# Stage loads two blocks sooner, and a written-out order for VectorE and ScalarE around seven block products

## The chip, the cores and the metric

The kernel runs on the 8 cores of one Trainium2 chip. Each core takes 4 of the 32 batches and all of the weights; the cores do not talk to each other. The metric is the device time in microseconds (us) of the slowest core.

## What is computed

```python
def cond(x, embedding, W0, b0, W1, b1, W2, b2, weight, bias_k):
    h = gelu(embedding @ W0 + b0); h = gelu(h @ W1 + b1)
    att = softmax(h @ W2 + b2)                      # (32, 8)
    agg_w = einsum('bk,koi->boi', att, weight)      # a 128x128 mix per batch
    agg_b = att @ bias_k
    return einsum('boi,bih->boh', agg_w, x) + agg_b[:, :, None]

def ffn(x):                                         # x: (32, 128, 2048)
    base = einsum('bsd,od->bso', x, W_base) + b_base
    weights = sparsemax(einsum('bsd,ed->bse', x, W_router) + b_router)
    h = einsum('bsd,edr->bser', x, lora_A)
    return base + einsum('bser,bse,ero->bso', h, weights, lora_B)

result = x + ffn(cond(x))
```

The kernel computes U = x W first (W holds lora_A, the router and W_base side by side, 2184 columns) and applies the 128x128 mix of each batch to U. The bias agg_b then meets the column sums of W, which VectorE adds up from the same weight tiles ("the bias term's sums": `acc`, `acc_pair`, folded into `wsum`, spread over the partitions by GpSimd).

## The kernel before, in words

Every fp32 operand is split into a rounded high part (`hi`, made by ScalarE, helper line L546) and the rest (`lo`, made by VectorE, L693), and each product is three matmuls: hi·hi (L1139), hi·lo or lo·hi (L1140), and L1141. So a weight tile costs one ScalarE and one VectorE pass, and one more VectorE pass for the sums.

W is cut into five column blocks of widths 392, 512, 256, 512, 512. The contraction over 2048 runs in 16 chunks of 128 rows, which come in pairs ("pair i" is two chunks; the ring of weight tiles holds 8 pairs, so the load of pair i waits until TensorE has used pair i-8, L419). Blocks 0 to 2 (pairs 0 to 23) are plain. For blocks 3 and 4, the first 8 chunks are computed for both blocks and all batches with seven products in place of eight (a Strassen-like scheme over the halves of the contraction, the blocks and the batches). They are named ONE, FIVE, SIX, THREE, SEVEN, FOUR, TWO, in the order in which TensorE takes them, and are pairs 24 to 37, two for each product; a product has 24 matmuls of 512 columns. The other 8 chunks of both blocks are plain again: pairs 38 to 41 for block 3 and 42 to 45 for block 4.

The seven products need made operands:

- weight sums: FIVE (pairs 26, 27) and SEVEN (32, 33) add a staged quarter of W to a landed one (`add_staged`, L750); SIX and THREE add the pair two before (`add_before`, L756).
- four x operands: `make_a(0)` to `make_a(3)` (L777, L780, L783, L787 with L789), split like all others (`hi_a`, `lo_a`). They go to FIVE, SIX, SEVEN and FOUR. `make_a(3)` needs the quarter that `load_a(3)` brings (L454, tile `xe_raw`).
- the staged quarters go through two buffers: `stage(0)` is `w_first`, `stage(1)` is a part of `res`. Buffer 1 takes in turn an x quarter (`make_a(0)`), a W quarter (pair 27) and an x quarter (`make_a(2)`); buffer 0 takes the W quarters of pairs 26, 32 and 33.
- joins: `join_two`, `join_lower`, `join_seven`, `join_right`, `join_upper` (L862 to L883) add or subtract products in PSUM and in two kept tiles. TensorE starts block 3's plain part only after the fifth, `join_upper` (L1308, `joined` at 5).

Each engine works through its own queue in order. All loads are issued by SyncE (SP) in the order of the pairs, and a wait in SP's program holds every load behind it. In VectorE's program a loop over steps `t` calls `prepare(i)` for the pairs up to `t + 5` and then does what hangs on step t (outputs `finish`, `add_bias`, joins); ScalarE has a loop of the same shape. So the order around the products follows from the distance of 5 pairs and the step at which a thing is hung:

```python
for t in range(PAIRS, WHOLE + TAIL_PAIRS):
    while i < upto(t):
        i += 1
        prepare(i)
    ...
    if t == of_product(TWO, 0):
        join_upper()
```

By this order `join_upper` comes behind the sums and splits of pairs 38 to 41 and behind `add_bias(3)`. `load_seven` and `load_five` do not exist yet; their loads are L437 and L440 to L443. After product ONE TensorE multiplies block 2's U by the mix (`output(2, 0)`, `output(2, 1)`), for which VectorE has to make `u_lo` (`lo_u(2, ...)`).

Of the kernel before, what the change touches and what calls it, by code (L numbers as in the profile page):

```python
# [39 lines left out]
PLAIN = 3  # L40
# [91 lines left out]
LAST_MIX_AT = {(0, 4): 0, (0, 5): 1, (0, 6): 2, (0, 7): 3}  # L132
# [7 lines left out]
def build(nc, x_t, x_rows, w_tiles, lora_b, b_base, b_router, weight, bias_k, b2, cond_pack, out):  # L140
    with ExitStack() as ctx:
# [112 lines left out]
        stage_in = [sem(f"stage_in{s}") for s in range(2)]  # L254
# [133 lines left out]
        def _(sp):  # L388
# [33 lines left out]
            def load_stage(k, src):  # L422

                if k == 0:
                    sp.wait_ge(mix_split, 1)
                if k == 1:
                    sp.wait_ge(wsum_added, sums_of(2 * PAIRS + 1))
                if k == 2:
                    sp.wait_ge(a_added, 1)
                if k == 3:  # L430
                    sp.wait_ge(sum_made, made_by(of_product(FIVE, 0)))
                if k == 4:
                    sp.wait_ge(sum_made, made_by(of_product(FIVE, 1)))
                if k == 5:
                    sp.wait_ge(sum_made, made_by(of_product(SEVEN, 0)))
                if k % 2:
                    sp.dma_start(w_first[:, :, :], src).then_inc(stage_in[0], 16)  # L437
                elif k == 2:
                    for j in range(2):
                        sp.dma_start(stage(1)[:, 2 * j:2 * j + 2, :],  # L440
                                     src[:, j, :].rearrange("p (h n) -> p h n", n=MH)).then_inc(stage_in[1], 16)
                else:
                    sp.dma_start(stage(1), src).then_inc(stage_in[1], 16)  # L443
# [38 lines left out]
            for i in range(PAIRS + 1, NP):  # L482
# [61 lines left out]
        def _(act):  # L544
# [40 lines left out]
            def prepare(i):  # L585
                if i < FIRST:
                    hi_w(unit(2 * i))
                    return
                hi_late(i)
                if i == A1_AT + 1:  # L590
                    hi_a(0)
                if i == A2_AT + 1:
                    hi_a(1)
                if i == A3_AT:
                    hi_a(2)
                if i == A4_AT:
                    hi_a(3)

# [56 lines left out]
            for t in range(PAIRS, WHOLE + TAIL_PAIRS):  # L655
                n, j = t // PAIRS, t % PAIRS
                while i < upto(t):
                    i += 1
                    prepare(i)
                if j == 0 and n <= PLAIN:  # L660
                    hi_u(n - 1, 0)
                    hi_u(n - 1, 2)
# [6 lines left out]
                for b in range(BATCH):  # L669
                    if n < PLAIN and j == min((MIX0_AT if n == 1 else MIX_AT)[b] // 2 + 1, PAIRS - 1):  # L670
                        store(n - 1, b)
                if t == of_product(FIVE, 0):
                    keep(0, SET[LAST], 0, ONE)
                if t == of_product(SIX, 0):
                    keep(1, SET[LAST], 1, FIVE)
                    store(PLAIN - 1, 0)
                    store(PLAIN - 1, 1)
                if t == of_product(THREE, 0):
                    store(PLAIN - 1, 2)
                    store(PLAIN - 1, 3)  # L680
                if t == of_product(FOUR, 0):
                    act.wait_ge(joined, 3)
                    copy(kept(0), quad(SET[LAST - 1], 1)).then_inc(q_copied, 1)
# [7 lines left out]
        def _(dve):  # L691
# [50 lines left out]
            def staged(k):  # L742
                s = 1 - k % 2
                dve.wait_ge(stage_in[s], ((1, 3, 4) if s else (1, 2, 3))[k // 2] * 16)
                return stage(s)

            def add_staged(i, k):
                landed(i)
                tile = halves(pair_raw(i))
                nc.vector.tensor_tensor(out=tile, in0=tile, in1=staged(k), op=ALU.add).then_inc(sum_made, 1)  # L750
# [22 lines left out]
            def make_a(k):  # L773
                raw, _, _ = a_item(k)
                dve.wait_ge(a_in[k], 16)
                if k == 0:
                    nc.vector.tensor_tensor(out=raw, in0=raw, in1=staged(0), op=ALU.subtract).then_inc(a_added, 1)  # L777
# [4 lines left out]
                if k == 2:  # L782
                    nc.vector.tensor_tensor(out=raw, in0=raw, in1=staged(4), op=ALU.subtract).then_inc(a_added, 1)  # L783
# [7 lines left out]
            def prepare(i):  # L791
                if i < FIRST:
                    add_pair(i)
                    lo_w(unit(2 * i))
                    return
                p, j = (i - FIRST) // HP, (i - FIRST) % HP
                if i >= WHOLE:
                    landed(i)
                    j = i - WHOLE
                    if j < TAIL_PAIRS:  # L800
                        add_late(acc_pair, HP - 1 + j, acc_pair[:, :, :], pair_raw(i), pair_added)
                        if j == TAIL_PAIRS - 1:
                            fold(acc_pair, HP + j, LAST - 1, pair_added)
                    else:
                        j -= TAIL_PAIRS
                        add_late(acc, 2 * HP - 1 + j, acc[:, :, :], pair_raw(i), last_added)
                        if j == TAIL_PAIRS - 1:
                            fold(acc, 2 * HP + j, LAST, last_added)
                    lo_late(i)
                    return  # L810
                if i == A1_AT:
                    make_a(0)
                if p == ONE and j == HP - 1:
# [5 lines left out]
                if p == FIVE:  # L819
                    add_staged(i, 1 + j)  # L820
                    if j == 0:
                        make_a(1)
                    if j == HP - 1:
                        dve.wait_ge(hwt_split, 1)
                        dve.wait_ge(sum_made, made_by(i))
                        add_late(acc_pair, 0, pair_raw(i - 1), pair_raw(i), pair_added)
                        lo_a(0)
                if p == SIX:
                    add_before(i)
                    lo_late(i - HP)  # L830
                    if j == HP - 1:
                        lo_a(1)
                if p == THREE:
                    add_before(i)
                    lo_late(i - HP)
                if p == SEVEN:
# [540 lines left out]
```

## Time and profile before

| | us |
|---|---|
| median of 3 runs (242.75 to 243.8) | 243.74 |
| the profiled execution's own time | 241.31 |
| its span, slowest core (core 3) | 239.2 |
| spans of the 8 cores | 236.1 to 239.2 |
| TensorE busy in the span | 215.1 (90%) |
| VectorE busy | 179.1 (75%) |
| ScalarE busy | 82.3 (34%) |
| GpSimd busy | 19.0 (8%) |
| bytes read from HBM | 37.44 MB, mean 174 GB/s |

The busy shares are averages over the span. The 2.1 us between the span and the profiled execution's time lie outside the first and the last instruction. TensorE's granted clock is 2.4 GHz nearly everywhere; the trace lists the few stretches at 1.2 GHz.

### The profile page before, as it was taken

The numbers are of one execution on the slowest core, as the hardware profiler recorded it, in microseconds if no ns is written. First come the engines' busy times: TensorE is split into PE (matmuls) and PEld (weight loads), VectorE is DVE, ScalarE is ACT, GpSimd is POOL, SyncE is SP. The second block draws the span as 40 slices with busy tenths as digits, with TensorE's granted clock in tenths as the row PEclk, the third lists the DMA queues.
The fourth block names the chain that finished last, engine by engine and source line by source line (L and its number), as shares of the span: only waits on it lengthen the run. The fifth ranks groups of instructions, "written<-read, shape, count | busy, mean of one in ns | idle before, by whom it ended". The sixth has DMA issues, their size and how long they took to land.

```text
span 239.2 us, 2790 instructions; the slowest of 8 cores (236.1 to 239.2 us)
## 1 busy us (share of the span) xinstructions
PE 215.1 (90%) x1079; PEld 187.1 (78%) x1079; DVE 179.1 (75%) x225; ACT 82.3 (34%) x122; POOL 19.0 (8%) x20
## 2 busy tenths in 40 slices
PE   8998999999999999999965995999109999999993
PEld 7897999988888889999945884888008888888882
DVE  4478989799999799676679966999899700858213
ACT  4468589981114014131323517530460000211011
POOL 0010005000006000300000000000033330000000
PEclk9999999999999999999997999999957999999999
DMA  4999999935941757899999379749700000031102
GB/s 128 270 312 323 315 265 274 309 127 140 264 125 44 167 187 181 224 230 259 253 306 317 123 162 317 238 136 408 235 0 0 0 0 0 3 132 44 64 24 88
DMA packets 24606, 41.80 MB, mean 175 GB/s; under 512 B 2834, under 2 KB 12690, under 8 KB 24338
## 3 DMA queue, kind: packets, MB, share of 16 engines
q1 hardware_dynamic: 22866, 39.54, 55.1%
q10 hardware_dynamic: 1728, 2.10, 3.6%
q8 instruction: 8, 0.13, 0.2%
q14 instruction: 4, 0.03, 0.1%
HBM read 37.44 MB, written 4.19 MB: 174 GB/s over the span
## 4 chain that ended last, share of the span: by engine, by line
PE 59%; DMA 15%; DVE 14%; issue 5%; SPq 4%; ACT 1%; DVEq 0%
PE ps L1139 20%; PE ps L1141 19%; PE ps L1140 19%; DMA w_raw<-in_w_tiles 5%; DMA xe_raw<-in_x_t 4%; DVE w_lo L693 4%; DMA res<-in_w_tiles 3%; DMA out<-res 3%; DVE acc_pair L766 2%; SPq L390 1%; SPq L470 1%; DVE w_raw L756 1%; DVE res L1010 1%; DVE res L1025 1%; DVE res L1033 1%
## 5 line engine op out<-in xcount | busy, mean ns | idle before, releaser
L1139 PE MATMUL ps<-w_hi,x_hi 128*128 128x512 f32 (+2 forms) x278 | 100.1, 360 | 13.6 <-DVE ps L883 11.0
L1141 PE MATMUL ps<-w_hi,x_lo 128*128 128x512 f32 (+2 forms) x278 | 99.3, 357 | 0.0
L1140 PE MATMUL ps<-w_lo,x_hi 128*128 128x512 f32 (+2 forms) x278 | 99.3, 357 | 0.0
L1139 PEld LDWEIGHTS ps<-w_hi,x_hi 128*128 128x128 f32 x278 | 52.8, 190 | 20.9 <-DVE ps L883 11.4
L1141 PEld LDWEIGHTS ps<-w_hi,x_lo 128*128 128x128 f32 x278 | 52.7, 190 | 6.6
L1140 PEld LDWEIGHTS ps<-w_lo,x_hi 128*128 128x128 f32 x278 | 52.9, 190 | 6.3
L546 ACT ACTIVATE w_hi<-w_raw 128x1024 fp32r<-128x1024 f32 (+2 forms) x40 | 37.4, 959 | 58.2 <-DVE w_raw L750 16.9
L693 DVE TENSOR_TENSOR w_lo<-w_raw,w_hi 128x1024 fp32r<-128x1024 f32 (+2 forms) x40 | 43.7, 1099 | 0.3 <-ACT w_hi L546 0.3
L540 POOL PARTITION_ALL_REDUCE wsum_bc<-wsum x5 | 17.7, 3548 | 162.4 <-DVE wsum L771 84.1
L693 DVE TENSOR_TENSOR u_lo<-ps,u_hi 128x512 fp32r<-128x512 f32 (+2 forms) x12 | 10.6, 912 | 23.8 <-ACT u_hi L546 23.8
L546 ACT ACTIVATE u_hi<-ps 128x512 fp32r<-128x512 f32 (+2 forms) x12 | 8.9, 772 | 56.3 <-PE ps L1141 56.3
L1033 DVE TENSOR_TENSOR res<-ps,res 128x512 f32<-128x512 f32 (+1 forms) x20 | 11.3, 581 | 11.5 <-PE ps L1141 11.4
L693 DVE TENSOR_TENSOR x_lo<-x_raw,x_hi 128x512 fp32r<-128x512 f32 (+1 forms) x14 | 14.3, 1025 | 5.7 <-ACT x_hi L546 5.6
L725 DVE TENSOR_TENSOR acc<-acc,w_raw 128x1024 f32<-128x1024 f32 (+2 forms) x16 | 15.2, 953 | 0.0
L546 ACT ACTIVATE x_hi<-x_raw 128x512 fp32r<-128x512 f32 (+1 forms) x13 | 10.7, 826 | 6.6 <-DMA x_raw<-in_x_t 6.5
L1025 DVE SCALAR_TENSOR_TENSOR res<-wsum_bc,mixb,res 128x512 f32<-128x512 f32 (+1 forms) x20 | 11.5, 637 | 0.0
L1139 PE MATMUL ps<-u_hi,mix_hi 128*128 128x512 f32 (+2 forms) x19 | 7.2, 380 | 4.8 <-DVE u_lo L693 4.8
L1010 DVE TENSOR_TENSOR res<-res,bias_bc 128x2048 f32<-128x2048 f32 (+1 forms) x5 | 9.3, 1858 | 0.0
L766 DVE TENSOR_TENSOR acc<-acc,w_raw 128x1024 f32<-128x1024 f32 x6 | 8.2, 1370 | 0.1
L1139 PEld LDWEIGHTS ps<-u_hi,mix_hi 128*128 128x128 f32 x19 | 3.8, 202 | 5.5 <-DVE u_lo L693 5.2
L630 ACT ACTIVATE res<-kern,att_bc 128x128 f32<-128x128 f32 x24 | 7.3, 387 | 0.0
L1140 PE MATMUL ps<-b_lo,hwt_hi 128*128 128x512 f32 (+1 forms) x20 | 7.2, 361 | 0.0
(123 smaller groups left out, 200.3 us busy)
## 6 DMA issues: line engine op xcount, KB each, us to landing
w_raw<-in_w_tiles SPq DMA_DIRECT2D x29, 512.0 KB, 7.9
x_raw<-in_x_t SPq DMA_DIRECT2D x6, 512.0 KB, 10.8
res<-in_x_rows SPq DMA_DIRECT2D x3, 1024.0 KB, 8.5
x_raw<-in_x_t SPq DMA_DIRECT2D x8, 256.0 KB, 7.4
out<-res SPq DMA_DIRECT2D x8, 256.0 KB, 2.4
w_raw<-in_w_tiles SPq DMA_DIRECT2D x7, 256.0 KB, 4.4
res<-in_w_tiles SPq DMA_DIRECT2D x8, 196.0 KB, 7.7
w_raw<-in_w_tiles SPq DMA_DIRECT2D x4, 392.0 KB, 12.1
```

The lines of the kernel that those rows point to most:

```text
L540: nc.gpsimd.partition_all_reduce(wsum_bc[:, n % 2, 0:WIDTH[n]], wsum[:, 0:WIDTH[n]], P, bass.bass_isa.ReduceOp.add).then_inc(wsum_ready, 1)
L546: return nc.scalar.activation(dst, src, ACT.Copy)
L630: nc.scalar.activation(product(k)[:, b * CH:(b + 1) * CH], kern[:, k, :], ACT.Copy, scale=att_bc[:, b * KERN + k:b * KERN + k + 1]).then_i ...
L693: return nc.vector.tensor_tensor(out=out, in0=a, in1=hi.bitcast(F32), op=ALU.subtract)
L725: nc.vector.tensor_tensor(out=total, in0=pair_raw(i - 1) if j == 1 else total, in1=pair_raw(i), op=ALU.add)\
L766: nc.vector.tensor_tensor(out=total[:, :, :], in0=a, in1=b, op=ALU.add).then_inc(done, 1)
L1010: nc.vector.tensor_tensor(out=rows, in0=rows, in1=cols, op=ALU.add).then_inc(res_biased, 1)
L1025: nc.vector.scalar_tensor_tensor(out=rows, in0=wsum_bc[:, n % 2, LEAD[n]:WIDTH[n]], scalar=mixb[:, b:b + 1], in1=rows, op0=ALU.mult, op1=A ...
L1033: nc.vector.tensor_tensor(out=rows, in0=ps[:, bank_set, b, LEAD[n]:WIDTH[n]], in1=rows, op=ALU.add)\
L1139: mm(dst, a_hi, m_hi, start=start, stop=False, skip_group_check=onto)
L1140: mm(dst, a_hi, m_lo, start=False, stop=False, skip_group_check=onto)
L1141: return mm(dst, a_lo, m_hi, start=False, stop=stop, skip_group_check=onto)
```

## The change

- Loads. A third staging buffer, `stage(2)` (the space of `acc_pair`, free until the sums of block 3 begin), takes the x quarter for `make_a(0)`. Both W quarters of FIVE are now loaded right after pair 20 (before: after pairs 26 and 27). SEVEN's first W quarter and the x quarter of `make_a(2)` are loaded right after pair 28 (before: after pairs 32 and 33), SEVEN's second right after `load_a(2)`. Each W quarter is two DMAs of 256 KB where it was mostly one of 512 KB.
- The waits in SP's program: after pair 28 SP waits for pair 27's sum, then issues three DMAs, then those of `res(3)` and pair 29. After pair 33 it waits for `make_a(2)` (before: for pair 32's sum).
- VectorE and ScalarE: the loops stop at pair 28, and the rest is written out line by line. `lo_a(1)` moves behind `lo_u(2, ...)`; `make_a(2)` and both `finish(2, 0..1)` move ahead of SEVEN's first sum; `make_a(3)` stays ahead of the split of pair 33; each join stands between the sums of pairs 36 to 40, and `join_upper` comes before pairs 40 and 41 and before `add_bias(3)`. ScalarE copies product FIVE (`keep(1)`) behind the split of pair 32, and no longer behind that of pair 33.
- TensorE: `output(3, b)` comes one chunk later; some flags without effect on the run.

```diff
-LAST_MIX_AT = {(0, 4): 0, (0, 5): 1, (0, 6): 2, (0, 7): 3}
+LAST_MIX_AT = {(0, 5): 0, (0, 6): 1, (0, 7): 2, (1, 0): 3}
...
+            if s == 2:
+                return halves(acc_pair[:, :, :])
...
+            def load_first_pair():
+                sp.wait_ge(hwt_split, 1)
+                sp.dma_start(stage(2), x_quarter(0, 1)).then_inc(stage_in[2], 16)
+
+            def load_rows(s, src):
+                for j in range(2):
+                    if s == 1:
+                        sp.dma_start(stage(1)[:, 2 * j:2 * j + 2, :], src[:, j, :].rearrange("p (h n) -> p h n", n=MH)).then_inc(stage_in[1], 16)
+                    else:
+                        sp.dma_start(w_first[:, j, :], src[:, j, :]).then_inc(stage_in[0], 16)
+
+            def load_five(j):
+                if j == 0:
+                    sp.wait_ge(wsum_added, sums_of(2 * PAIRS + 1))
+                else:
                     sp.wait_ge(mix_split, 1)
...
+                load_rows(j, w_quarter(1, LAST - 1, j))
+
+            def load_three_x():
+                sp.wait_ge(sum_made, made_by(of_product(FIVE, 1)))
+                sp.dma_start(stage(1), x_quarter(1, 1)).then_inc(stage_in[1], 16)
+
+            def load_seven(j):
+                if j == 0:
                     sp.wait_ge(sum_made, made_by(of_product(FIVE, 0)))
...
+                else:
+                    sp.wait_ge(a_added, 3)
+                load_rows(j, w_quarter(0, LAST - 1, j))
...
-                if i == FIRST - 3:
+                if i == FIRST - 4:
+                    load_five(1)
                     load_a(0, x_quarter(0, 0))
-                    load_stage(0, x_quarter(0, 1))
+                    load_first_pair()
+                    load_five(0)
                 if i == of_product(ONE, 1):
                     load_a(1, x_quarter(1, 1))
-                if i == of_product(FIVE, 0):
-                    load_stage(1, w_quarter(1, LAST - 1, 0))
-                if i == of_product(FIVE, 1):
-                    load_stage(2, w_quarter(1, LAST - 1, 1))
-                if i == of_product(SEVEN, 0):
-                    load_stage(3, w_quarter(0, LAST - 1, 0))
+                if i == of_product(SIX, 0):
+                    load_three_x()
+                    load_seven(0)
                 if i == of_product(SEVEN, 1):
                     load_a(2, x_quarter(0, 1))
-                    load_stage(4, x_quarter(1, 1))
-                    load_stage(5, w_quarter(0, LAST - 1, 1))
+                    load_seven(1)
...
+            hi_late(of_product(SIX, 1))
+            hi_u(PLAIN - 1, 0)
+            hi_u(PLAIN - 1, 2)
+            hi_late(of_product(THREE, 0))
+            hi_late(of_product(THREE, 1))
+            keep(0, SET[LAST], 0, ONE)
+            store(PLAIN - 1, 0)
+            store(PLAIN - 1, 1)
+            hi_a(2)
+            hi_late(of_product(SEVEN, 0))
+            keep(1, SET[LAST], 1, FIVE)
+            hi_late(of_product(SEVEN, 1))
...
+            add_before(of_product(SIX, 1))
+            lo_late(of_product(FIVE, 1))
+            lo_u(PLAIN - 1, 0)
+            lo_u(PLAIN - 1, 2)
+            add_agg(PLAIN - 1)
+            add_before(of_product(THREE, 0))
+            lo_late(of_product(SIX, 0))
+            lo_a(1)
+            add_before(of_product(THREE, 1))
+            lo_late(of_product(SIX, 1))
+            finish(PLAIN - 1, 0)
+            finish(PLAIN - 1, 1)
+            lo_late(of_product(THREE, 0))
+            make_a(2)
+            add_staged(of_product(SEVEN, 0), 4)
+            lo_late(of_product(THREE, 1))
+            lo_a(2)
+            finish(PLAIN - 1, 2)
+            finish(PLAIN - 1, 3)
+            lo_late(of_product(SEVEN, 0))
+            add_staged(of_product(SEVEN, 1), 5)
+            join_two()
+            make_a(3)
+            lo_late(of_product(SEVEN, 1))
+            lo_late(of_product(FOUR, 0))
+            lo_late(of_product(FOUR, 1))
+            lo_a(3)
+            join_lower()
+            for j in range(HP):
+                landed(of_product(TWO, j))
+                add_late(acc, 1 + j, acc[:, :, :], pair_raw(of_product(TWO, j)), last_added)
+                lo_late(of_product(TWO, j))
+            join_seven()
+            sum_whole(WHOLE)
+            join_right()
+            sum_whole(WHOLE + 1)
+            join_upper()
+            sum_whole(WHOLE + 2)
+            add_bias(LAST - 1)
+            sum_whole(WHOLE + 3)
+            for i in range(WHOLE + 4, NP):
+                sum_whole(i)
```

`sum_whole(i)` is the sum of a plain pair and its split: `add_late`, the fold after a block's last pair, `lo_late`.

## Rows read from the trace of the kernel before

**Rows 1.** TensorE in order of time, core 3: start, length, line, matmul [idle before]

```profile
128.31 0.58 PE L1139 MATMUL ps<-u_hi,mix_hi 128*128 128x256 f32 x1 [4.75 <-DVE u_lo L693]
...
138.05 0.40 PE L1139 MATMUL ps<-w_hi,x_hi 128*128 128x512 f32 x1
...
143.33 0.39 PE L1141 MATMUL ps<-w_hi,x_lo 128*128 128x512 f32 x1
146.29 0.50 PE L1139 MATMUL ps<-w_hi,x_hi 128*128 128x512 f32 x1 [2.58 <-ACT keep_five L546]
...
179.39 0.79 PE L1139 MATMUL ps<-w_hi,x_hi 128*128 128x512 f32 x1 [11.01 <-DVE ps L883]
```

**Rows 2.** Stretches: busy time of each engine, then PEclk (1 is full), DMA share, GB/s

```profile
114.00:120.00 6.00, 6.00 (x45) 5.63 (x44) 4.12 (x4) 2.01 (x2) 0.00 (x0) 1.00 0.94 254
...
126.00:132.00 6.00, 3.69 (x16) 3.56 (x17) 6.00 (x10) 1.84 (x4) 0.00 (x0) 0.72 1.00 316
...
144.00:150.00 6.00, 3.71 (x16) 3.09 (x17) 3.68 (x6) 4.25 (x5) 0.00 (x0) 1.00 0.96 311
...
174.00:180.00 6.00, 0.61 (x2) 0.51 (x3) 5.97 (x7) 3.28 (x4) 2.85 (x1) 0.50 0.00 0
...
180.00:200.00 20.00, 20.00 (x85) 16.44 (x84) 10.02 (x9) 0.00 (x0) 5.43 (x2) 0.94 0.00 0
```

**Rows 3.** VectorE in order of time, core 3, around the products

```profile
115.77 1.23 DVE L750 TENSOR_TENSOR w_raw<-w_raw,res 128x1024 f32<-128x1024 f32 x1 [3.04 <-DMA res<-in_w_tiles]
...
124.15 1.22 DVE L756 TENSOR_TENSOR w_raw<-w_raw 128x1024 f32<-128x1024 f32 x1 [1.28 <-DMA w_raw<-in_w_tiles]
...
136.02 1.22 DVE L750 TENSOR_TENSOR w_raw<-w_raw,w_first 128x1024 f32<-128x1024 f32 x1
137.16 0.75 DVE L1033 TENSOR_TENSOR res<-ps,res 128x256 f32<-128x256 f32 x2
...
138.95 1.22 DVE L783 TENSOR_TENSOR x_raw<-x_raw,res 128x1024 f32<-128x1024 f32 x1
142.07 1.23 DVE L750 TENSOR_TENSOR w_raw<-w_raw,w_first 128x1024 f32<-128x1024 f32 x1 [1.89 <-DMA w_first<-in_w_tiles]
...
149.77 1.23 DVE L787 TENSOR_TENSOR xe_raw<-xe_raw,x_hi 128x1024 f32<-128x1024 f32 x1 [1.38 <-DMA xe_raw<-in_x_t]
151.03 1.23 DVE L789 TENSOR_TENSOR xe_raw<-xe_raw,x_lo 128x1024 f32<-128x1024 f32 x1
...
155.57 2.29 DVE L1010 TENSOR_TENSOR res<-res,bias_bc 128x2048 f32<-128x2048 f32 x1
...
171.71 1.23 DVE L877 TENSOR_TENSOR ps<-ps,keep_five 128x1024 f32<-128x1024 f32 x1 [1.16 <-ACT keep_two L546]
...
178.11 1.23 DVE L883 TENSOR_TENSOR ps<-ps,keep_two 128x1024 f32<-128x1024 f32 x1
```

**Rows 4.** SyncE's queue in order of time, core 3: issues of loads

```profile
107.01 1.21 SPq L440 DMA_DIRECT2D res<-in_w_tiles  x2
...
137.27 0.37 SPq L437 DMA_DIRECT2D w_first<-in_w_tiles  x1
...
139.07 0.46 SPq L454 DMA_DIRECT2D xe_raw<-in_x_t  x1
```

**Rows 5.** DMA issues of short stretches: size, us to landing (113.2, 139 us core 3; 139 us core 2)

```profile
w_raw<-in_w_tiles SPq DMA_DIRECT2D x1, 512.0 KB, 10.9
...
xe_raw<-in_x_t SPq DMA_DIRECT2D x1, 512.0 KB, 10.7
...
xe_raw<-in_x_t SPq DMA_DIRECT2D x1, 512.0 KB, 8.2
```

**Rows 6.** A three-microsecond stretch of the same core, columns as in Rows 2

```profile
135.00:138.00 3.00, 3.00 (x20) 2.69 (x20) 3.00 (x5) 1.57 (x2) 0.00 (x0) 1.00 0.02 5
```

**Rows 7.** VectorE's and ScalarE's queues earlier, in block 1

```profile
77.78 0.68 DVE L725 TENSOR_TENSOR acc<-w_first,w_raw 128x512 f32<-128x512 f32 x1
...
85.07 0.63 ACT L546 ACTIVATE w_hi<-w_raw 128x512 fp32r<-128x512 f32 x1 [7.95 <-DVE res L1033]
```

More of the change, by code:

```diff
@@ L253, in build @@
         a_in = [sem(f"a_in{k}") for k in range(4)]
-        stage_in = [sem(f"stage_in{s}") for s in range(2)]
+        stage_in = [sem(f"stage_in{s}") for s in range(3)]
         a_added = sem("a_added")
@@ L654, in _ @@
             i = EARLY - 1
-            for t in range(PAIRS, WHOLE + TAIL_PAIRS):
+            for t in range(PAIRS, FIRST):
                 n, j = t // PAIRS, t % PAIRS
-                while i < upto(t):
+                while i < min(upto(t), FIRST - 1):
                     i += 1
-                    prepare(i)
-                if j == 0 and n <= PLAIN:
+                    hi_w(unit(2 * i))
+                if t == FIRST - 4:
+                    hi_a(0)
+                if upto(t) >= FIRST:
+                    hi_late(upto(t))
+                if upto(t) == of_product(FIVE, 0):
+                    hi_a(1)
+                if j == 0:
                     hi_u(n - 1, 0)
@@ L669, in _ @@
                 for b in range(BATCH):
-                    if n < PLAIN and j == min((MIX0_AT if n == 1 else MIX_AT)[b] // 2 + 1, PAIRS - 1):
+                    if j == min((MIX0_AT if n == 1 else MIX_AT)[b] // 2 + 1, PAIRS - 1):
                         store(n - 1, b)
[L672 to L683, printed above, removed]
+            hi_late(of_product(SIX, 1))
[10 more added lines that the diff above has]
+            hi_late(of_product(SEVEN, 1))
+            store(PLAIN - 1, 2)
+            store(PLAIN - 1, 3)
+            hi_late(of_product(FOUR, 0))
+            hi_late(of_product(FOUR, 1))
+            hi_a(3)
+            hi_late(of_product(TWO, 0))
+            hi_late(of_product(TWO, 1))
+            hi_late(WHOLE)
+            hi_late(WHOLE + 1)
+            act.wait_ge(joined, 3)
+            copy(kept(0), quad(SET[LAST - 1], 1)).then_inc(q_copied, 1)
+            for i in range(WHOLE + 2, NP):
+                hi_late(i)
             hi_u(LAST - 1, 0)
@@ L740, in lo_late, with add_staged @@
                 minus(lo, raw, hi).then_inc(w_split, 1)
[L742 to L747, printed above, removed]
+            def add_staged(i, count):
                 landed(i)
+                s = (i - FIRST) % HP
+                dve.wait_ge(stage_in[s], count * 16)
                 tile = halves(pair_raw(i))
-                nc.vector.tensor_tensor(out=tile, in0=tile, in1=staged(k), op=ALU.add).then_inc(sum_made, 1)
+                nc.vector.tensor_tensor(out=tile, in0=tile, in1=stage(s), op=ALU.add).then_inc(sum_made, 1)
             def add_before(i):
@@ L776, in make_a @@
                 if k == 0:
-                    nc.vector.tensor_tensor(out=raw, in0=raw, in1=staged(0), op=ALU.subtract).then_inc(a_added, 1)
+                    dve.wait_ge(stage_in[2], 16)
+                    nc.vector.tensor_tensor(out=raw, in0=raw, in1=stage(2), op=ALU.subtract).then_inc(a_added, 1)
                 if k == 1:
@@ L794, in prepare @@
                     lo_w(unit(2 * i))
[L795 to L811, printed above, removed]
+                if i == of_product(ONE, 0):
                     make_a(0)
-                if p == ONE and j == HP - 1:
+                if i == of_product(ONE, 1):
+                    landed(i - 1)
                     landed(i)
@@ L818, in prepare @@
                     lo_late(i)
[L819 to L828, printed above, removed]
+                if i == of_product(FIVE, 0):
+                    add_staged(i, 2)
+                    make_a(1)
@@ L829, in prepare @@
+                if i == of_product(FIVE, 1):
+                    add_staged(i, 2)
+                    lo_a(0)
+                    dve.wait_ge(sum_made, made_by(i))
+                    add_late(acc_pair, 0, pair_raw(i - 1), pair_raw(i), pair_added)
+                if i == of_product(SIX, 0):
                     add_before(i)
                     lo_late(i - HP)
[L831 to L835, printed above, removed]
@@ L1069, in _ @@
             i = EARLY - 1
-            for t in range(PAIRS, WHOLE + TAIL_PAIRS):
+            for t in range(PAIRS, FIRST):
                 n, j = t // PAIRS, t % PAIRS
@@ L1104, in _ @@
-                if t == of_product(THREE, 0):
-                    join_two()
-                if t == of_product(THREE, 1):
-                    add_bias(LAST - 1)
-                if t == of_product(SEVEN, 0):
-                    join_lower()
-                if t == of_product(FOUR, 0):
-                    join_seven()
-                    join_right()
-                if t == of_product(TWO, 0):
-                    join_upper()
+            add_before(of_product(SIX, 1))
+            lo_late(of_product(FIVE, 1))
```

94 lines of the change are left out of this document (24 added, 70 removed).

## The prediction

> **What bounds the kernel now.** I read TensorE's order of time first, to see where it stands still in a kernel in which it is busy 90% of the span. Through blocks 0 to 2 it never waits for long. Around the seven products it stands still three times: 4.75 us for `u_lo`, 2.58 us for ScalarE's copy of product FIVE, and 11.01 us for `join_upper` (L883) [rows 1]. That is 18.3 us. The stretches [rows 2] add a second price: after the first and the third stall the granted clock is at 1.2 GHz for a while (PEclk 0.72 in the stretch from 126, 0.50 in that from 174, and 0.94 over the 20 us from 180), after the 2.58 us stall it is not (1.00).
>
> What makes TensorE late is VectorE, then the loads. From pair 29's sum at 124.15 to the end of `join_upper` at 179.34 VectorE is the chain [rows 3]: a pass over 128x1024 starts 1.14 us after the one before (136.02 to 137.16), and it idles only for loads (1.89 us before 142.07, 1.38 before 149.77), for ScalarE's copies (1.16 before 171.71, among others). So an instruction taken out from ahead of `join_upper`, or an idle stretch of VectorE filled, brings the end forward one for one. In the stretch from 135 to 138 the DMA engines move 5 GB/s [rows 6]: SyncE is waiting there for pair 32's sum, and the load that `make_a(3)` needs is queued behind that wait.
>
> **The change part by part.**
>
> *FIVE's stage loads after pair 20.* VectorE's 3.04 us wait before pair 27's sum (115.77) goes [rows 3]. It alone gives nothing at the end, as VectorE waits once more for pair 29 at 124.15 (1.28 us). The price is in SyncE's queue: it now waits for pair 17's sum, which ends at 78.5, before it loads pair 21. With two issues of 1.21 us [rows 4] in between pair 21 goes out near 79.7, and a quarter of twice its size was used 4.8 us after its issue (137.27 to 142.07), so it lands by 85. ScalarE takes its next weight tile at 85.07 [rows 7]: hidden, 0. If the cover fails, it costs what it is late, a microsecond or two, in a stretch where TensorE does not wait.
>
> *Pair 29's landing.* Before, pair 29 lands 10.9 us after its issue [rows 5] and is summed at once, at 124.15 [rows 3], so it was issued at 113.2. Now SyncE first waits for pair 27's sum. VectorE is free for it at 115.77 - 3.04 = 112.7 at the latest, so the wait ends between 112.9 and 113.9; then come one x quarter, two W halves (1.21 us again), `res(3)`, and pair 29 at about 115. Ahead of it stand 2.0 MB newly issued and itself 0.5 MB, but the 1 MB of FIVE's quarters that clogged the queues at 101 to 115 has gone; at the 254 to 316 GB/s of rows 2, 2.5 MB and some 0.3 MB left of pair 28 take 9 to 11 us from 113. That is 122.0 to 125.0. I take no change, 124.15: as many bytes stand ahead of it as before. Bounds for the range: 2 us earlier, 3 us later.
>
> *`lo_a(1)` behind `lo_u(2)`.* One pass of 1.14 us leaves the path to TensorE's restart; ScalarE's two passes (split of pair 29, `hi_u`) then decide, so about 0.6 us of it is kept, and TensorE restarts near 127.7. It hangs on VectorE afterwards, so this is worth 0 at the end.
>
> *From pair 29 to `make_a(2)`.* Before, pair 32's sum ends 137.24 - 124.15 = 13.1 us after pair 29's starts. Now `make_a(2)` stands in its place (same size), with `finish(2, 0..1)` ahead of it, 0.75 us in the row, 0.67 in the queue, and a wait of 0.4 for `hi_u`: 14.2 us, so 138.3. This is a loss of 1.1 us.
>
> *The load for `make_a(3)`.* SyncE's wait after pair 33 is now for `make_a(2)`. Before, the first issue at 137.27 to the landing of the x quarter at 149.75 (139.07 + 10.7 [rows 4, 5]) took 12.5 us, with 1.5 MB ahead of it. Now the same bytes stand ahead, in one issue more, and two issues of 1.21 us replace one of 0.37 (a spacing of 0.4): +0.7. Landing: 138.3 + 12.5 + 0.7 = 151.5, that is 1.75 us later than before. Bounds: core 2 has 8.2 in place of 10.7 for the same issue [rows 5], so -2.5; on the other side +2, a contention like that of pair 29's 10.9.
>
> The Trainium skill, "DMA: Bandwidth & Descriptors", section "Anatomy of one DMA — SWDGE (gpsimd) path", gives every DMA a fixed cost of about 2.0 us (measured on GpSimd's path) and would have loads batched, which speaks against halving the quarters; were it paid in series here, the landing would be at 153.5 and the time 2.0 us longer. The two halves of the 107.01 issue show it only in part, since loads in flight overlap.
>
> *While VectorE waits.* By my count it has `add_staged(32)`, three splits, `finish` twice, `add_staged(33)` and `join_two` behind `make_a(2)`, 7.5 us plus some waiting for the quarter (142.07 - 137.27 = 4.8 us from issue to use before [rows 3, 4]): it is done by 146.8 and idles 4.7 us until 151.5. The split of pair 33 is behind `make_a(3)`, so TensorE, which has SEVEN's first half done at about 151.6, stands still until 151.5 + 2.4 + 1.14 = 155.0. That is a new stall of some 3.5 us where there was none. It costs nothing by itself: TensorE has spare time, next step. The old 2.58 us stall goes, because the copy of FIVE comes behind pair 32's split (near 141) and is needed at 143.
>
> *From `make_a(3)` to `join_upper`.* `make_a(3)` takes 2.4 us (149.77 to 151.03, plus 1.14) [rows 3]. Behind it stand three splits, `lo_a(3)`, `join_lower`, two sums and two splits (36, 37), `join_seven`, sum and split of 38, `join_right`, sum and split of 39, `join_upper`: 16 passes of 1.135 = 18.2. With the last pass's tail that is 20.65 us, where before it was 179.34 - 149.77 = 29.6 us. (178.11 plus 1.23 is 179.34.) The difference reconciles: what leaves the stretch is `add_bias(3)` 2.2, sums, splits and fold of pairs 40 and 41 5.2, `join_two` 1.14, and ScalarE's wait of 1.16 (two passes cover it now); the split of pair 33 comes in, 1.14; 0.4 is small gaps. So `join_upper` ends at 151.5 + 20.65 = 172.1, and before at 179.3: 7.2 us sooner.
>
> *Is TensorE ready by then?* A product takes 143.33 - 138.05 + 0.23 = 5.5 us [rows 1]. FOUR starts with `lo_a(3)` at 158.4 and ends at 163.9, TWO at 169.4. It waits 2.7 us for `join_upper`, so VectorE still sets the end by 2.7 us. The load for pairs 36 to 39 lands well before its use.
>
> *The clock.* A wait of 2.7 us is like the one of 2.58, after which the clock stayed full [rows 2]. Before, the restart at 179.39 ran at 1.2 GHz until 182.4 (0.94 over 20 us is 2.4 us at half [rows 2]), 3 us in which half of the work of a full clock was done: 1.4 us given back. Bounds: 0 (the clock falls again) to 3, if the slowest core is one with a longer slow stretch.
>
> *The end.* What was moved behind `join_upper` (pair 40, `add_bias(3)`, pair 41 and its fold, then 42 to 45) is some 17.5 us of VectorE against 22 us of TensorE in block 3's plain part: hidden. `output(3)` one chunk later waits for nothing that it did not before. 0 us.
>
> **Sum.** 7.2 + 1.4 = 8.6 us. On the profiled execution 241.31 becomes 232.7 (span 230.6). That execution lies 2.4 us under the median of the runs, so I take the saving off the median: 243.74 - 8.6 = 235.1 us.
>
> **Rivals.**
>
> A, *the load for `make_a(3)` no longer decides*. It lands at 147 to 149, as core 2's row would have it [rows 5], the new idle stretch shrinks, and the end is up to 5 us sooner: 231.5. For it speaks that two of ScalarE's stores of block 2 no longer stand behind pair 33's split, and so run before this load and not beside it; against it, the bytes ahead of it in the same queue are the same.
>
> B, *pair 29 lands late*. It stands behind a wait and four DMAs that it did not stand behind before, so 127 in place of 124.15, and the whole of VectorE's chain follows: 238.1. For it: in rows 2 the engines are 94% busy in that stretch. Against it: FIVE's 1 MB has left it.
>
> C, *it ends slower than before*: the same queue, place and mechanism, with pair 29 so late that it eats everything. Break-even is a landing 8.6 us later, at 132.8, which is 17.8 us after its issue where the row has 10.9; at 134 the time is 245. No row has such a delay.
>
> D, *the gain does not arrive*, within 0.5% of 243.74: VectorE's idle stretch before `make_a(3)` would have to grow from 4.7 to 13 us, a load of 21 us. Then the new order only trades one wait for another.
>
> **Chances.** Forecast 0.62 (own range 233.3 to 237), A 0.14, B 0.14, C 0.04, D 0.06. About 0.5%, 1.2 us, is what a measurement here tells from no change. Faster 0.90, same 0.06, slower 0.04. The range takes in A and most of B, 231 to 239.5.
>
> **What would show it.** TensorE: first wait ending near 127.7, none before THREE, a new one of 3 to 4 us inside SEVEN, and 2 to 3 us before block 3's plain part, with PEclk 1.00 behind it. VectorE: L787's counterpart at about 151.5 behind an idle stretch on `xe_raw`, and 20.65 us from there to the end of `join_upper`; if that is over 22, a cover named above is gone. SyncE: pair 29 issued near 115, the x quarter of `make_a(3)` near 140. The prediction is wrong if pair 29 lands after 127, or if VectorE's wait for `xe_raw` is over 7 us.

## The result, and the profile after

The changed kernel takes 235.73 us (median of 4 runs, 235.61 to 236.74) where the kernel before takes 243.77 us (243.74 without one run of 255.26). The ratio is 0.9693, 95% interval 0.9648 to 0.9737: 8.0 us faster between the medians, 7.5 by the ratio. The forecast was 235.1 us, range 231 to 239.5. The profiled executions differ by less, 241.31 to 235.84 us, 5.5 us. On the chips of the two later batches TensorE's mean granted clock was near 0.87 on most cores, so their times are compared only within a batch, and there also by the level median, which takes only the runs in which neither half of the chip (die) lags the other.

The page of the changed kernel begins:

```profile
span 233.8 us, 2792 instructions; the slowest of 8 cores (229.9 to 233.8 us)
...
PE 216.7 (93%) x1079; PEld 188.2 (80%) x1079; DVE 179.7 (77%) x225; ACT 83.3 (36%) x122; POOL 18.9 (8%) x20
...
PE 74%; DVE 11%; DMA 9%; issue 3%; SPq 1%; ACT 0%; DVEq 0%; ACTq 0%
```

The work is the same; in the chain that ended last TensorE's share is 74%, where it was 59%. TensorE in order of time, core 3 (start, length, line, then the idle time before it and what ended it), answers to [rows 1]:

```profile
129.84 0.58 PE L1149 MATMUL ps<-u_hi,mix_hi 128*128 128x256 f32 x1 [7.08 <-DVE u_lo L705]
...
156.35 0.50 PE L1149 MATMUL ps<-w_hi,x_hi 128*128 128x512 f32 x1 [1.79 <-DVE w_lo L705]
159.81 0.47 PE L1149 MATMUL ps<-w_hi,xe_hi 128*128 128x512 f32 x1 [0.44 <-issue]
...
173.38 0.80 PE L1149 MATMUL ps<-w_hi,x_hi 128*128 128x512 f32 x1 [2.40 <-DVE ps L867]
```

The last stall has shrunk from 11.01 to 2.40 us and the one before THREE is gone, but the first has grown from 4.75 to 7.08 us, and there is a new one of 1.79 us inside SEVEN. VectorE in order of time, core 3, answers to [rows 3]:

```profile
110.66 1.22 DVE L759 TENSOR_TENSOR w_raw<-w_raw,res 128x1024 f32<-128x1024 f32 x1
...
126.26 1.22 DVE L765 TENSOR_TENSOR w_raw<-w_raw 128x1024 f32<-128x1024 f32 x1 [8.70 <-DMA w_raw<-in_w_tiles]
...
139.35 1.22 DVE L794 TENSOR_TENSOR x_raw<-x_raw,res 128x1024 f32<-128x1024 f32 x1
...
147.83 1.23 DVE L759 TENSOR_TENSOR w_raw<-w_raw,res 128x1024 f32<-128x1024 f32 x1 [2.06 <-DMA res<-in_w_tiles]
...
152.68 1.23 DVE L798 TENSOR_TENSOR xe_raw<-xe_raw,x_hi 128x1024 f32<-128x1024 f32 x1 [2.49 <-DMA xe_raw<-in_x_t]
...
172.09 1.23 DVE L867 TENSOR_TENSOR ps<-ps,keep_two 128x1024 f32<-128x1024 f32 x1
```

Pair 27's sum (110.66) waits for nothing now, where 3.04 us stood, and comes 5.1 us sooner. At pair 29 (126.26) that is more than lost: VectorE stands still for 8.70 us where it stood 1.28, and is 2.1 us later than before. From `make_a(3)` (152.68) to the end of `join_upper` (172.09 plus 1.23) it is 20.64 us, and was 29.57. SyncE's queue, core 3, answers to [rows 4]:

```profile
111.91 0.37 SPq L444 DMA_DIRECT2D res<-in_x_t  x1
112.32 0.98 SPq L433 DMA_DIRECT2D w_first<-in_w_tiles  x2
113.34 0.43 SPq L472 DMA_DIRECT2D res<-in_x_rows  x1
113.81 9.34 SPq L422 DMA_DIRECT2D w_raw<-in_w_tiles  x5
...
140.60 1.51 SPq L431 DMA_DIRECT2D res<-in_w_tiles  x2
142.16 1.23 SPq L422 DMA_DIRECT2D w_raw<-in_w_tiles  x2
143.44 0.47 SPq L462 DMA_DIRECT2D xe_raw<-in_x_t  x1
```

Four DMAs and SyncE's wait now stand directly ahead of pair 29 (the first of the five at 113.81). One of the four, the 1 MB of `res(3)` (113.34), stood there before as well, and SyncE had to wait for it. This is the same place in the chain of waits of the kernel before (start, length): a store of block 1's output, `res(3)`, pair 29.

```profile
105.89 6.90 DMA out<-res
112.81 0.37 SPq L464
113.23 10.90 DMA w_raw<-in_w_tiles
```

So pair 29 is issued 0.6 us later than before (113.81 and 113.23); the rest of its 2.1 us is a longer flight, 12.4 us in place of 10.9. In the chain of waits of the changed kernel (start, length) the two loads in question are these, which answer to [rows 5]:

```profile
113.81 12.42 DMA w_raw<-in_w_tiles
...
143.44 9.22 DMA xe_raw<-in_x_t
```

### The profile page after: what moved, and what is told of

It is laid out like the page before. It is cut to its first block, busy times and chain, and to the rows that moved or that the text cites. A ratio compares the mean times of both kernels' runs of the same rounds, so it can differ in the third digit from the quotient of the medians.

```text
span 233.8 us, 2792 instructions; the slowest of 8 cores (229.9 to 233.8 us)
## 1 busy us (share of the span) xinstructions
PE 216.7 (93%) x1079; PEld 188.2 (80%) x1079; DVE 179.7 (77%) x225; ACT 83.3 (36%) x122; POOL 18.9 (8%) x20
## 4 chain that ended last, share of the span: by engine, by line
PE 74%; DVE 11%; DMA 9%; issue 3%; SPq 1%; ACT 0%; DVEq 0%; ACTq 0%
PE ps L1149 23%; PE ps L1150 22%; PE ps L1151 22%; DMA w_raw<-in_w_tiles 5%; DMA xe_raw<-in_x_t 4%; PE ps L1163 3%; DVE w_lo L705 2%; PE ps L1176 2%; PE ps L1230 2%; DVE acc L775 1%; DVE w_raw L759 1%; DVE acc_pair L775 1%; DVE ps L867 1%; DVE xe_raw L798 1%; DVE w_raw L765 1%
## 5 line engine op out<-in xcount | busy, mean ns | idle before, releaser
L552 ACT ACTIVATE w_hi<-w_raw 128x1024 fp32r<-128x1024 f32 (+2 forms) x40 | 37.9, 962 | 62.7 <-DMA w_raw<-in_w_tiles 30.9
L1017 DVE TENSOR_TENSOR res<-ps,res 128x512 f32<-128x512 f32 (+1 forms) x20 | 11.2, 582 | 10.5 <-PE ps L1151 10.5
L705 DVE TENSOR_TENSOR x_lo<-x_raw,x_hi 128x512 fp32r<-128x512 f32 (+1 forms) x14 | 14.3, 1024 | 3.8 <-ACT x_hi L552 3.7
L765 DVE TENSOR_TENSOR w_raw<-w_raw 128x1024 f32<-128x1024 f32 x4 | 4.9, 1222 | 8.7 <-DMA w_raw<-in_w_tiles 8.7
L775 DVE TENSOR_TENSOR acc<-acc,w_raw 128x1024 f32<-128x1024 f32 x6 | 9.3, 1557 | 0.0
L1149 PE MATMUL ps<-w_hi,xe_hi 128*128 128x512 f32 x16 | 6.9, 434 | 0.4 <-issue 0.4
## 6 DMA issues: line engine op xcount, KB each, us to landing
x_raw<-in_x_t SPq DMA_DIRECT2D x6, 512.0 KB, 10.5
```

The lines of the kernel that those rows point to most:

```text
L552: return nc.scalar.activation(dst, src, ACT.Copy)
L705: return nc.vector.tensor_tensor(out=out, in0=a, in1=hi.bitcast(F32), op=ALU.subtract)
L765: nc.vector.tensor_tensor(out=pair_raw(i), in0=pair_raw(i), in1=pair_raw(i - HP), op=ALU.add).then_inc(sum_made, 1)
L775: nc.vector.tensor_tensor(out=total[:, :, :], in0=a, in1=b, op=ALU.add).then_inc(done, 1)
L1017: nc.vector.tensor_tensor(out=rows, in0=ps[:, bank_set, b, LEAD[n]:WIDTH[n]], in1=rows, op=ALU.add)\
L1149: mm(dst, a_hi, m_hi, start=start, stop=False, skip_group_check=onto)
```

## The experiments

Two theories to begin with. O: VectorE's order ahead of `join_upper` is the gain, and the sooner loads give nothing. L: the sooner loads carry it, as VectorE waits for loads.

**The order alone.** The changed kernel with SyncE's program and the staging buffers of before.

```diff
-                if i == FIRST - 4:
-                    load_five(1)
...
+                if i == FIRST - 3:
+                    load_a(0, x_quarter(0, 0))
+                    load_stage(0, x_quarter(0, 1))
...
-            add_staged(of_product(SEVEN, 1), 5)
+            add_staged(of_product(SEVEN, 1), 3)
```

> The new order of VectorE and ScalarE, with every load where it was before (two staging buffers, pair 29 ahead of SEVEN's quarters). Theory O (the order is the whole gain, the sooner loads cost something): pair 29 is summed at about 124 and not at 126, join_upper ends near 172, the time is that of the changed kernel or 1 us below, 234.5 to 236 us. Theory L (the sooner loads carry the gain, since VectorE waits for loads): most of the gain is gone, 240 to 244 us.

Measured: 234.95 us (before, on the same chip: 243.43), ratio 0.962, interval 0.9562 to 0.9678. All of the gain is there with the old loads. The interval overlaps that of the changed kernel, so the times do not show that the sooner loads cost something. VectorE and TensorE, slowest core (core 4):

```profile
116.97 1.23 DVE L753 TENSOR_TENSOR w_raw<-w_raw,res 128x1024 f32<-128x1024 f32 x1 [4.14 <-DMA res<-in_w_tiles]
...
125.29 1.23 DVE L759 TENSOR_TENSOR w_raw<-w_raw 128x1024 f32<-128x1024 f32 x1 [1.41 <-DMA w_raw<-in_w_tiles]
...
128.87 0.58 PE L1143 MATMUL ps<-u_hi,mix_hi 128*128 128x256 f32 x1 [4.03 <-DVE u_lo L699]
...
173.22 0.50 PE L1143 MATMUL ps<-w_hi,x_hi 128*128 128x512 f32 x1 [2.41 <-DVE ps L861]
```

The wait of 4.14 us before pair 27's sum is back and costs nothing at the end: it took the place of the long wait for pair 29. The last stall is 2.41 us, as in the changed kernel.

**The loads alone.** The kernel before with the changed SyncE program, in VectorE's old loop order.

```diff
-                s = 1 - k % 2
-                dve.wait_ge(stage_in[s], ((1, 3, 4) if s else (1, 2, 3))[k // 2] * 16)
+                s, count = ((2, 1), (0, 2), (1, 2), (0, 4), (1, 3), (1, 5))[k]
+                dve.wait_ge(stage_in[s], count * 16)
```

> The new loads, with the old loops that set the order of VectorE and ScalarE. Theory O: no gain, and a loss of 1 to 5 us, since pair 29 lands 2 us later and SEVEN's second quarter, now issued after make_a(2), is wanted at once by the next instruction of VectorE, which idles some 5 us for it where it idled 1.9: 244 to 249 us. Theory L: 236 to 240 us.

Measured: 248.71 us, ratio 1.0242, interval 1.018 to 1.0305: slower than before. TensorE of its slowest core (core 7) stands still three times, for 20.8 us in all where it was 18.3; VectorE's two rows below show the loads it waits for:

```profile
127.31 1.22 DVE L762 TENSOR_TENSOR w_raw<-w_raw 128x1024 f32<-128x1024 f32 x1 [7.24 <-DMA w_raw<-in_w_tiles]
...
149.43 1.23 DVE L756 TENSOR_TENSOR w_raw<-w_raw,res 128x1024 f32<-128x1024 f32 x1 [6.10 <-DMA res<-in_w_tiles]
...
131.46 0.58 PE L1145 MATMUL ps<-u_hi,mix_hi 128*128 128x256 f32 x1 [7.55 <-DVE u_lo L699]
...
153.65 0.79 PE L1145 MATMUL ps<-w_hi,x_hi 128*128 128x512 f32 x1 [6.34 <-ACT keep_five L552]
...
185.28 0.80 PE L1145 MATMUL ps<-w_hi,x_hi 128*128 128x512 f32 x1 [6.93 <-DVE ps L889]
```

SEVEN's second quarter is issued after `make_a(2)` and is the next thing that the old order wants. Theory L, which expected 236 to 240 us, falls.

**`join_upper` late.** The changed kernel, one line moved.

```diff
-            join_upper()
             sum_whole(WHOLE + 2)
             add_bias(LAST - 1)
             sum_whole(WHOLE + 3)
+            join_upper()
```

> The changed kernel with join_upper put back behind the sums and splits of pairs 40 and 41, the fold and add_bias(3). Theory O says that VectorE's chain up to join_upper sets the restart of TensorE one for one: these are 2.27 + 2.2 + 2.9 = 7.4 us more ahead of it, TensorE's last stall grows from 2.4 to about 9.8 us, and with the clock's fall behind it the time is 242 to 245 us. If TensorE's own path or the loads decided, it would rise by under 3 us, to 239 at most.

Measured: 246.18 us, ratio 1.0102, interval 1.0057 to 1.0148. So this one line is worth more than the whole change: 10.5 us against the first batch of the changed kernel (246.18 - 235.73, on another chip; by the ratios, 0.0409 of 243.4, 10.0 us). That is above the 242 to 245 expected. The row of TensorE (core 4):

```profile
182.30 0.80 PE L1149 MATMUL ps<-w_hi,x_hi 128*128 128x512 f32 x1 [9.89 <-DVE ps L867]
```

The stall grew by 7.5 us, which is the 7.4 us of passes put ahead; the time grew by some 2.5 us more than that. Between the slowest cores of the two profiles (spans 244.7 and 233.8 us, 10.9 apart) the rest can be read: TensorE had begun to wait 1.4 us later (172.41 and 170.98); from the restart to the last matmul it took 57.3 us in place of 56.1, with a clock of 0.50 from 182 to 186 and of 0.77 from 186 to 190; and 0.8 us more lie behind the last matmul. The first and the last of these are differences between two executions, on two chips, and not the work of the line that was moved.

**Pair 29 first.** The changed kernel; SyncE issues pair 29 ahead of the four DMAs.

```diff
-RES_AFTER = [14, 15, 22, 28, 39]
+RES_AFTER = [14, 15, 22, 29, 39]
...
-                if i == of_product(SIX, 0):
+                if i == of_product(SIX, 1):
                     load_three_x()
                     load_seven(0)
```

> The changed kernel with one edit in SyncE's program: pair 29 is issued ahead of the wait for pair 27's sum, of the x quarter, of SEVEN's first quarter and of res(3). Theory P (these stand ahead of pair 29 and make it late; VectorE idles 8.7 us for it and everything behind follows): pair 29 is summed at about 119 to 121, TensorE's 7.1 us stall behind product ONE shrinks to under 2 us, and the time falls by 4 to 6 us to 230 to 232. Theory Q (the DMA engines are full there, and what is not late at pair 29 is late at pairs 30 and 31 or at make_a(2)): under 1.5 us of it arrives, 234 to 236.

Measured: 233.18 us, ratio 0.9543, interval 0.9471 to 0.9616, about 3.6 us under the changed kernel by the ratios (0.0150 of 243.4); the two intervals do not meet. That is between the two theories, and both have a part. SyncE, VectorE and TensorE, slowest core (core 6; the last of the first four issues is pair 29):

```profile
101.50 11.77 SPq L422 DMA_DIRECT2D w_raw<-in_w_tiles  x4
113.31 0.47 SPq L444 DMA_DIRECT2D res<-in_x_t  x1
...
120.05 1.23 DVE L765 TENSOR_TENSOR w_raw<-w_raw 128x1024 f32<-128x1024 f32 x1 [1.12 <-DMA w_raw<-in_w_tiles]
...
129.93 1.23 DVE L765 TENSOR_TENSOR w_raw<-w_raw 128x1024 f32<-128x1024 f32 x1 [4.17 <-DMA w_raw<-in_w_tiles]
...
136.42 0.50 PE L1149 MATMUL ps<-w_hi,x_hi 128*128 128x512 f32 x1 [3.99 <-DVE res L1017]
```

Pair 29 is summed 6.2 us sooner, and TensorE's 7.08 us stall is gone. Its issue ends at 113.27 and so began at 112.9, 0.9 us sooner than in the changed kernel, or 2.2 us sooner if both are counted from pair 26's issue (101.50 here, 100.17 there). That is the most that SyncE's wait and the issues behind it can be worth. The flight is shorter by 5.3 us, about 7.1 us in place of 12.4: what makes pair 29 late is above all what is loaded ahead of it. But the four DMAs are now ahead of pair 30, for which VectorE waits 4.17 us, and TensorE waits 3.99 us before SIX. Between the slowest cores of the two profiles (230.6 and 233.8 us) `join_upper` starts only 1.1 us sooner (170.98, was 172.09); 1.3 us come from the clock, which stayed full behind the last stall, and 0.7 lie behind the last matmul.

**Which of the four.** Only `res(3)`, 1 MB that is first used by `add_bias(3)` at 175.5, is moved.

```diff
-RES_AFTER = [14, 15, 22, 28, 39]
+RES_AFTER = [14, 15, 22, 35, 39]
```

It ran in two batches, each beside the changed kernel itself:

> The changed kernel with only the 1 MB load res(3) moved from ahead of pair 29 to behind pair 35. Of the 2.5 MB in front of and with pair 29, 1 MB goes. Theory bytes (pair 29 is late for what stands ahead of it in the queue): it lands some 3 to 4 us sooner, at 122 to 123.5, VectorE follows, and the time falls by 2.5 to 4 us to 232 to 233.5. Theory wait (it is late for SyncE's wait for pair 27's sum and the issue at 113.8): under 1 us.

> The changed kernel as it is, beside the next three on one chip, to tell them from it and to see whether the gain on the profiled execution (241.31 to 235.84, 5.5 us) or that between the medians (243.77 to 235.73, 8.0 us) is the one that repeats. Theory: some 8 us, 235 to 236.5, as 241.31 was a fast draw of the kernel before. Rival: 5.5 us, 237 to 238.5.

> res(3) behind pair 35, again. On two undisturbed cores of the earlier run pair 29 was summed at 122.2 and 120.3 and the spans were 227.3 and 223.2. Theory bytes: 4 us or more under the changed kernel, 230 to 232.5. Theory wait: under 1 us.

> The changed kernel as it is, a second time, as in the earlier run the TensorE clock was near 0.87 on all cores and the times are not comparable with the first ones. On a chip at full clock: the 8 us between the medians repeats, 235 to 236.5 (theory), or only the 5.5 us between the profiled executions, 237 to 238.5 (rival).

Measured: 242.74 beside 248.37 us, and 243.59 beside 246.8 us: 5.6 and 3.2 us less, and 4.0 and 4.8 by the level medians. The ratio of the changed kernel to the kernel before is 0.9708 in the second (246.8 to 255.31), interval 0.9508 to 0.9908, so a gain repeats, near the 3% of the first batch. These are no times at full clock. But in many runs some cores had a mean clock of 0.95 or more, and their spans can be put side by side. The table has this for all kernels of the two batches: the level median, and the median span of the cores at full clock (how many there are).

| | level median, 1st | 2nd | full-clock cores, 1st | 2nd |
|---|---|---|---|---|
| kernel before | 253.0 | 255.2 | 237.6 (16) | 238.8 (6) |
| changed kernel | 248.0 | 248.1 | 230.6 (6) | 230.1 (4) |
| `res(3)` later | 244.0 | 243.4 | 226.4 (14) | 227.5 (6) |
| splits first | 244.8 | 244.5 | 228.4 (22) | 228.7 (6) |
| all of it | 240.8 | 240.4 | 222.0 (6) | 222.8 (8) |

A level median rests on one to three runs, and those of the changed kernel lie up to 2.7 us apart. On the cores at full clock the change is worth 7.0 and 8.7 us, which is nearer the 8.0 between the first medians than the 5.5 between the profiled executions, and `res(3)` later another 4.2 and 2.6, where 2.5 to 4 were expected. The row of pair 29's sum on core 0, first of the changed kernel, then of this one (second batch):

```profile
138.62 1.23 DVE L765 TENSOR_TENSOR w_raw<-w_raw 128x1024 f32<-128x1024 f32 x1 [7.13 <-DMA w_raw<-in_w_tiles]
```

```profile
134.69 1.23 DVE L765 TENSOR_TENSOR w_raw<-w_raw 128x1024 f32<-128x1024 f32 x1 [3.59 <-DMA w_raw<-in_w_tiles]
```

3.9 us sooner. Pair 29 was issued 0.9 us sooner (126.88, was 127.75), as this core was already 0.7 us ahead at pair 26, and the flight is 3.1 us shorter, 7.8 us in place of 10.9, with 1 MB less ahead of it: again the bytes more than the wait. The 3.59 us that are left belong to SyncE's wait, which stayed, and to the other three DMAs together.

**Splits into the gap.** The splits of pairs 33 and 34 ahead of `make_a(3)`.

```diff
-            make_a(3)
             lo_late(of_product(SEVEN, 1))
             lo_late(of_product(FOUR, 0))
+            make_a(3)
             lo_late(of_product(FOUR, 1))
```

> The changed kernel with the splits of pairs 33 and 34 moved ahead of make_a(3), into the stretch in which VectorE idles for the load of make_a(3) (2.5 us on core 3, up to 5.2 on others). Theory O (VectorE's chain sets the end one for one): 1.5 to 2.3 us less, 233.3 to 234.5, and TensorE's stall inside SEVEN goes. Rival: pair 33's split was behind a load that now delays it anyway, or TensorE has come to set the end: under 0.7 us.

> The splits of pairs 33 and 34 ahead of make_a(3), again, at full clock. VectorE's chain theory: 1.5 to 2.3 us under the changed kernel, 233.3 to 234.5; rival: under 0.7 us. At 0.87 of the clock it was 4.2 us below the changed kernel, more than the two passes.

Measured: 244.16 beside 248.37 us, and 244.93 beside 246.8 us: 4.2 and 1.9 us less, 3.2 and 3.6 by the level medians, and 2.2 and 1.4 on the cores at full clock, where 1.5 to 2.3 were expected. So it is worth about the two passes (2.3 us); that it was more at the lower clock is not explained. On core 0 of the second batch the wait for `xe_raw` is 0.76 us, where it is 3.89 in the changed kernel.

**All of it.** Pairs 29 and 30 first, `res(3)` behind pair 35, `load_a(3)` ahead of `load_seven(1)` and its wait, and the two splits.

```diff
-RES_AFTER = [14, 15, 22, 28, 39]
+RES_AFTER = [14, 15, 22, 35, 39]
...
-                if i == of_product(SIX, 0):
+                if i == of_product(THREE, 0):
                     load_three_x()
                     load_seven(0)
                 if i == of_product(SEVEN, 1):
                     load_a(2, x_quarter(0, 1))
-                    load_seven(1)
                 if i == of_product(FOUR, 1):
                     load_a(3, x_quarter(1, 0))
+                    load_seven(1)
...
-            make_a(3)
             lo_late(of_product(SEVEN, 1))
             lo_late(of_product(FOUR, 0))
+            make_a(3)
```

> The changed kernel with pairs 29 and 30 issued ahead of the wait for pair 27's sum and of SEVEN's quarters, res(3) behind pair 35, the load of make_a(3) ahead of the wait for make_a(2), and the splits of pairs 33 and 34 ahead of make_a(3). Theory: VectorE's waits for pair 29 (8.7 us), pair 30 (4.2 in the run with pair 29 first) and xe_raw (2.5 to 5) are all gone, join_upper ends at 162 to 165, or TensorE's own work sets the end, 228 in all by 215 us busy, less its overlap, plus some 9 us around it: 225 to 228. Rival (the DMA engines are the bound between 100 and 135): 230 or more.

> All of the edits together, again, at full clock. Two undisturbed cores of the earlier run had spans of 221.7 and 222.0, with make_a(3) at 143.2 and 145.0. With the slowest core some 2 to 4 us above these: 225 to 229. Rival (no better than res(3) moved alone, since SEVEN's second quarter is then what VectorE waits for, 1.8 to 2.2 us on these cores): within 1 us of that run.

Measured: 240.39 beside 248.37 us, and 240.42 beside 246.8 us; ratio to the kernel before 0.9404, interval 0.9331 to 0.9477. It is faster than both kernels, by 6.4 to 8.0 us than the changed one, and by 3.2 us than `res(3)` moved alone in the second batch (240.42 and 243.59), so the rival named for that batch falls. Two cores of each profile ran at full clock, and there the spans are to be compared with 228.2 to 232.1 us, those of the changed kernel's cores at full clock in the same two batches; these are cores 4 and 5 of the first batch (span, mean clock):

```profile
core 4: 221.7 us, clock 0.992
core 5: 222.0 us, clock 0.991
```

`make_a(3)` starts on these two at 143.18 and 145.00 without a wait. What is left: VectorE waits 1.8 and 2.2 us for SEVEN's second quarter, and TensorE 2.40 and 0.81 us for `join_upper`. The forecasts of 225 to 228 and 225 to 229 us are for a chip at full clock and were not tested as times; the spans of the 14 cores at full clock are 221.6 to 224.3 us.

## Why the prediction came out as it did

**Right, by its own numbers.** From pair 29's sum to the end of `make_a(2)`: 14.2 us forecast, 14.3 measured (126.26 to 140.57). From `make_a(3)` to the end of `join_upper`: 20.65 forecast, 20.64 measured; on each of the changed kernel's 8 cores 19.4 us lie between the starts of the two. The stall before THREE went; the last stall is 2.40 us (2.7 forecast). FIVE's sooner loads were costed at 0, and "the order alone" does not speak against it. Their cover was thinner than said, though: pair 21 went out at 80.56 and not at 79.7, and ScalarE waited for it until 86.47, 1.4 us behind the old 85.07. TensorE did not wait there, so it cost nothing. That the order is the gain was shown from both sides.

**The steps that failed.**

*Pair 29's landing.* "I take no change, 124.15: as many bytes stand ahead of it as before." It came at 126.3, 12.4 us after its issue in place of 10.9. That is inside the bounds, but not the value taken. With FIVE's megabyte gone the DMA engines were less full while SyncE still waited for pair 27's sum, and then everything came at once. The first row is from the kernel before, the other two are from the changed kernel (the stretch, the busy times, and at the end clock, DMA share, GB/s):

```profile
109.00:112.00 3.00, 3.00 (x27) 3.00 (x26) 1.90 (x3) 0.38 (x1) 0.00 (x0) 1.00 1.04 190
...
109.00:112.00 3.00, 3.00 (x28) 3.00 (x27) 3.00 (x4) 2.21 (x3) 0.00 (x0) 1.00 0.65 142
...
120.00:126.00 6.00, 2.76 (x13) 1.95 (x11) 0.00 (x0) 0.00 (x0) 0.00 (x0) 0.93 0.99 273
```

The room that the earlier loads had made was not used, since SEVEN's quarter and `res(3)`, which could have used it, stood behind that wait. And the sum divided the bytes ahead of pair 29 by the whole rate. From 112.0 to its landing at 126.2 core 3 moved 3.91 MB, while pair 29 and the four DMAs ahead of it are 2.6 MB and pair 28 had at most 0.5 MB left: some 0.8 MB or more went to loads issued behind pair 29, which the sum had put at nothing. Worth 2.1 us, this is near rival B (127). Rival B gave as its ground four DMAs "that it did not stand behind before"; they were three, as `res(3)` stood there before, and so did a wait. TensorE's first stall, "ending near 127.7", ended at 129.84.

*The load for `make_a(3)`.* 13.2 us from SyncE's release to the landing, 12.05 measured (140.60 to 152.65, the issue at 143.44 taking 9.22 us): 1.15 us less, towards rival A. Against the Trainium skill's fixed cost for each DMA ("DMA: Bandwidth & Descriptors", section "Anatomy of one DMA — SWDGE (gpsimd) path"): with one DMA more ahead of it than before, this load landed no later after the release than the old 12.5 us, so the 2.0 us in series is not seen here; the DMA engines were less full than before, though (a share of 0.29 from 138 to 141, where it was 0.75), which would hide a part of it. But VectorE waited 2.06 us for SEVEN's second quarter, used 7.2 us after its issue and not 4.8, and so only 2.49 us for `xe_raw` and not 4.7.

*The clock.* "A wait of 2.7 us is like the one of 2.58, after which the clock stayed full." Core 3 waited 2.40 us and went on at 1.2 GHz: in the stretch from 172 to 176 its clock is 0.62, as on core 7, and 0.69 on core 4; the five other cores have 1.00, and two of them, 2 and 5, had waited just as long (2.41 and 2.40 us). Stalls of like length had unlike ends, so one row was no ground for the 1.4 us, and the slowest core did not get them: from the restart to the last matmul core 3 took 56.1 us in both kernels. The size of the term was right: on the slowest core of "the order alone", where the clock stayed full behind a wait of 2.41 us, it was 54.7.

*The stall inside SEVEN.* 3.5 us forecast, 1.79 measured, as TensorE itself came later there. It cost nothing, as said.

**The sum.** On core 3, `join_upper` ended at 173.32 (172.1 forecast): 1.2 us short. The clock: 1.4 us short. And 4.3 us lie between the last matmul and the end of the span where 3.7 did: 0.6 us. Together 3.2 us: of the 8.6 forecast, 5.5 came between the profiled executions, 241.31 to 235.84. That 235.1 was nevertheless near the median has another ground: the profiled execution of the kernel before was 2.4 us under its median, that of the changed kernel at its median. The saving was put on the median, and between the medians it is 8.0. So the sum was too large by 3 us on the execution from which it was made, and that the forecast is within 0.6 us of the median is in part luck: the other runs of the kernel before in the first two batches took 242.75 us or more, so 241.31 was an unusually quick one, and how a usual execution spends the other 2.4 us, no trace here shows.

## What to carry to other kernels

Ask of an engine that feeds the bound engine not what it does, but what it does ahead of the one result that is waited for: moving that one line back costs more than all of the change gave. A load moved sooner is no gain by itself: look at what then stands ahead of, and flies beside, the load that is wanted next. Put that load ahead of any wait in the issuing queue, as a wait bunches what stands behind it, and large loads that are wanted late behind it. Count for its landing more than the bytes ahead of it, since loads issued behind it take a part of the rate. Where a saving hangs on one row (a clock that stayed up once), look at the same place on all cores before it goes into the sum.

## What was not expected of the hardware

In one execution of the changed kernel, after stalls of 2.40 to 2.45 us at the same place, the granted clock stayed at 2.4 GHz on two cores (2 and 5) and fell to 1.2 on three (3, 4 and 7); after 2.58 us in the kernel before (core 3) it stayed. On the two later chips most cores had a mean clock of 0.87 while two cores in the same execution, a pair within a die, had 0.99, with spans of 222 beside 236 to 238 us.
